# Residual stream kept transposed and shifted: features on partitions between layers, fewer transposes, two products that hold weights

## The chip, the cores and the metric

The kernel runs on one core of a Trainium2 chip. The metric is the device time of one execution in microseconds (us). The engines of the core work side by side, each through its own queue in order: TensorE (PE in the profile, with its weight loads as PEld), VectorE (DVE), ScalarE (ACT), GpSimd (POOL) and the DMA queues (SP is the one used here). They meet only at semaphores.

## The reference, cut to what matters

Everything is float32. There are 8 sequences of 256 tokens with 128 features. A first stage adds a small gated mixing with a context to `x`. Its layer norm then goes through six layers; each has local attention (16 heads of 64, windows of 32 tokens that see themselves and the window before) and a gated feed-forward part:

```python
def shift_tokens(t):                     # upper 64 features come from the token before
    a, s = jnp.split(t, 2, -1)
    s = jnp.pad(s, ((0, 0), (1, 0), (0, 0)))[:, :-1]
    return jnp.concatenate([a, s], -1)
...
for i in range(DEPTH):                   # DEPTH = 6
    x = attn_layer(shift_tokens(x), Wqkv[i], q_scale[i], k_scale[i], Wo[i]) + x
    x = ffn_layer(shift_tokens(x), ln_g[i], ln_b[i], W1[i], b1[i], W2[i], b2[i]) + x
```

`attn_layer` makes q, k and v (128 to 3 x 1024 features), normalizes q and k over each head, turns them by rotary tables, attends in windows and projects 1024 features back to 128 with `Wo`. `ffn_layer` is a layer norm, a product with `W1` (128 to 2 x 341), `a * gelu(gate)`, and a product with `W2`. The output is `x + tanh(g) * result`.

## The kernel before, in words

One unit of work is a **batch** m: one sequence in one layer, 48 in all (`NBL`), ordered layer by layer. Each engine runs the same loop `for n in range(NBL + 4): step(n)`, and a step is a list written out by hand in which each entry is a piece of one batch: `qkv(n, i)` belongs to the newest batch, `turn(n - 1, g)` to the one before, `attend(n - 2, ...)` and `project(n - 3, ...)` to older ones. So four or five batches are in flight, and the order on each engine is the order of its list; semaphores only hold an entry back. 44 steps (n = 4 to 47) are full; the first ones and the last four hold fewer entries.

What a batch goes through, with the engine and its line in the profile:

- `turn_y` (PE, L421): two transposes of the residual stream `Y`, which lies with tokens on partitions, into the bank M1; `evac_y` (ACT, L652 and L653) copies them to `YT` with features on partitions, the upper half one token further (that is the shift).
- `qkv` (PE, L442): 12 products with 512 columns (`CHUNKS`), into two banks KB in turn. For 8 of them ACT squares the bank (L745), and then VectorE reads it twice (`rope`, L884 and L887); four are values that ACT copies (`evac_v`, L737). A bank is written again when its last reader is through.
- `squares_sum` (DVE, L898), `clamp` (POOL, L1053), `roots` (ACT, L659 to L663), `add` and `scale` (POOL, L1060 and L1071) make q and k; `turn` (PE, L456) transposes them in eight groups of four into TQ, and `evac_turned` (ACT, L722) copies them out.
- `sims` (PE, L478): q times k in tiles of 64 x 32, for each half of the sequence in four parts of 16 products; then `maxima` and `shifts` (DVE, L919, L928), `exps` (ACT, L729), `sums` and `inverse_sums` (DVE), `norm` (POOL, L1046), `turned` (DVE, L869), eight DMAs on SP (`places`).
- `attend` (PE, L508): tiles of 64 x 64, 16 products each for (r, phase), copied by `evac_o` (ACT, L714) to `OTS`. Before, `attend(., 1, 1)` is cut into two halves.
- `project` (PE, L522): for each of two token tiles, 8 products with a slice of `OTS` held as weights and 128 columns of `Wo` streamed; `add_heads` (DVE, L862) adds the stream and writes `YC`.
- `shifted` (PE, L533, L534): two products with a shift and a carry matrix for the upper half of the features; `low_half` and `high_half` (ACT, L676, L682) put `XS` together; `stats` (DVE, L908, L912), `inverse_deviation` (POOL, L1036 to L1040), `normalize_xs` (ACT, L691), `turn_xn` (PE, L542), `evac_xn` (ACT, L699).
- `ffn_in_mm` (PE, L557) in three pieces of two products with 256 columns, `gelu` (ACT, L707), `gated` (DVE, L948); `ffn_out_mm` (PE, L571): for each token tile three products of 128 columns with `U` held as weights; `add_ffn` (DVE, L956) writes the new `Y`, which `turn_y` of the next layer reads.

PSUM is full: KB0, KB1, TQ and SP with two banks each, M0, M1.

Of the kernel before, what the change touches and what calls it, by code (L numbers as in the profile page):

```python
# [12 lines left out]
NB = 8  # L13
# [26 lines left out]
PARTS = [(0, 12), (12, 16)]  # L40


def flamingo_kernel(nc, x, ctx, g_xattn, g_ffn, wqkv, q_scale, k_scale, wo, ln_g, ln_b, w1, b1, w2, b2,
                    c_cos, c_sin, c_mask, c_ident, c_shift, c_carry, out):
# [4 lines left out]
    with ExitStack() as es:  # L49
# [26 lines left out]
        shift = sb("shift", [P, P])  # L76
        carry = sb("carry", [P, P])
# [24 lines left out]
        YC = sb("YC", [P, 2, TILES, D])  # L102
        XS = sb("XS", [P, TILES, D])
# [13 lines left out]
        CTX = T2[:, 0:4, :].rearrange("p a n -> p (a n)").rearrange("p (k d) -> p k d", d=D)  # L117
        QS = QT[:, 0:3, :].rearrange("p a n -> p (a n)").rearrange("p (l n) -> p l n", l=DEPTH)
# [11 lines left out]
        M0t = M0[:, 0:TILES * D].rearrange("p (t d) -> p t d", t=TILES)  # L130
# [31 lines left out]
        yt_ready = sem("yt_ready")  # L162
# [43 lines left out]
        y_ready = sem("y_ready")  # L206
        o_ready = sem("o_ready")
# [31 lines left out]

        block = es.enter_context(nc.Block())  # L240
# [3 lines left out]
        def _(sp):  # L244
# [11 lines left out]
            sp.dma_start(shift[:, :], c_shift).then_inc(const_in, 16)  # L256
            sp.dma_start(carry[:, :], c_carry).then_inc(const_in, 16)
# [65 lines left out]
        def _(pe):  # L323
# [35 lines left out]

            pe.wait_ge(ident_in, 16)  # L360
# [5 lines left out]
            pe.wait_ge(const_in, 16 * 5)  # L366
# [776 lines left out]
```

## Time and profile before

| | |
|---|---|
| median of 3 runs | 1561.26 us (1559.97 to 1563.44) |
| the profiled execution: its own time | 1562.88 us |
| its span, from the first to the last instruction | 1561.1 us |
| PE busy | 96% |
| DVE busy | 85% |
| ACT busy, POOL busy | 74%, 74% |
| TensorE clock granted, mean | 0.99 |

The busy shares are means over the whole span, start and end included. "Chain" in the profile is the sequence of work that ended last, followed backwards from the last instruction, each time to what released it. A float32 product is two instructions in the trace (x16 for eight products), a transpose is one. Rows of the timeline overlap: the end of a matmul is modelled and lies some 0.16 us behind the start of what comes next, so that the time that a piece of work takes from an engine is read from its start to the start of the next piece.

### The profile page before, as it was taken

How to read it: one execution, taken by the hardware profiler on the slowest of the kernel's cores; microseconds unless marked ns; L12 is line 12 of the kernel's file. 1: busy time of each engine (PE TensorE's matmuls, PEld its weight loads, DVE VectorE, ACT ScalarE, POOL GpSimd, SP SyncE). 2: the span in 40 equal slices, each digit the busy share in tenths (PEclk: the TensorE clock that was granted, in tenths of full speed). 3: DMA queues.
4: the chain of work that ended last, by engine and by line, in shares of the span. 5: the costliest groups of instructions: out<-in, count | busy, mean ns of one | idle time of the engine just before them, and what ended most of it. 6: DMA issues, size and time to landing. Idle time of an engine off the chain costs nothing.

```text
span 1561.1 us, 56985 instructions
## 1 busy us (share of the span) xinstructions
PE 1503.8 (96%) x24322; PEld 1027.7 (66%) x24322; DVE 1319.9 (85%) x2181; ACT 1147.4 (74%) x1938; POOL 1150.5 (74%) x1158
## 2 busy tenths in 40 slices
PE   5779999999999999999999999999999999999986
PEld 4346666666666676676667666666666666666664
DVE  7688888888888888888888888888888888888862
ACT  3467777777777777777777777777777777777762
POOL 4867877878787777778777877878787777878750
PEclk9899999999999999999999999999999999999998
DMA  7011111211131121113111211211131121112111
GB/s 213 1 28 42 39 29 27 53 28 41 46 74 41 28 51 43 41 41 79 28 28 43 64 42 40 67 28 28 47 73 41 41 52 28 28 27 53 28 33 47
DMA packets 50867, 70.67 MB, mean 45 GB/s; under 512 B 9396, under 2 KB 24504, under 8 KB 50616
## 3 DMA queue, kind: packets, MB, share of 16 engines
q1 hardware_dynamic: 48072, 64.41, 17.6%
q8 instruction: 193, 3.16, 0.9%
q10 hardware_dynamic: 2544, 2.62, 0.5%
q14 instruction: 58, 0.48, 0.1%
HBM read 18.77 MB, written 1.05 MB: 13 GB/s over the span
## 4 chain that ended last, share of the span: by engine, by line
PE 92%; DVE 2%; issue 2%; POOL 2%; ACT 2%; DMA 1%; SPq 0%; POOLq 0%; ACTq 0%; DVEq 0%
PE KB L442 33%; PE TQ L456 11%; PE M L522 10%; PE TQ L508 10%; PE SP L478 10%; PE M L557 9%; PE M L571 4%; PE M L533 1%; PE M L542 1%; PE M L421 1%; DMA gates<-in_g_ffn 1%; POOL PB L1046 1%; PE M L534 1%; POOL T L1060 0%; PE SP L344 0%
## 5 line engine op out<-in xcount | busy, mean ns | idle before, releaser
L442 PE MATMUL KB<-Wqkv,YT 128*128 128x512 f32 x1152 | 610.2, 619 | 15.0 <-ACT YT L653 10.7
L1060 POOL TENSOR_TENSOR T<-T 128x512 f32<-128x512 f32 x384 | 480.7, 1274 | 0.8 <-DVE T L887 0.7
L1071 POOL TENSOR_TENSOR T<-T,RN 128x512 f32<-128x512 f32 x384 | 388.6, 1044 | 93.3 <-ACT RN L663 93.3
L884 DVE TENSOR_TENSOR T<-KB,TA 128x512 f32<-128x512 f32 x384 | 261.9, 682 | 101.7 <-ACT SQ L745 97.3
L745 ACT ACTIVATE SQ<-KB 128x512 f32<-128x512 f32 x384 | 229.2, 597 | 103.3 <-PE KB L442 101.2
L898 DVE TENSOR_REDUCE SSQ<-SQ 128x8 f32<-128x512 f32 x384 | 254.9, 675 | 46.5 <-ACT SQ L745 46.5
L887 DVE TENSOR_TENSOR T<-KB,TB 128x512 f32<-128x512 f32 x384 | 260.7, 679 | 0.0
L456 PEld LDWEIGHTS TQ<-ident,T 128*128 128x128 f32 x1536 | 181.7, 142 | 110.7 <-issue 81.5
L442 PEld LDWEIGHTS KB<-Wqkv,YT 128*128 128x128 f32 x1152 | 181.7, 191 | 74.4 <-issue 25.2
L456 PE MATMUL TQ<-ident,T 128*128 128x128 f32 x1536 | 219.9, 276 | 3.9 <-ACT OTS L714 2.4
L478 PEld LDWEIGHTS SP<-KT,QT 64*32 64x32 f32 x12288 | 128.8, 105 | 129.2 <-issue 89.1
L1046 POOL TENSOR_TENSOR PB<-PB,RS 128x1024 f32<-128x1024 f32 x96 | 182.7, 1903 | 38.8 <-DVE RS L941 38.7
L508 PEld LDWEIGHTS TQ<-PW,V 64*64 64x64 f32 x6144 | 136.7, 133 | 99.2 <-issue 86.7
L522 PE MATMUL M<-Wo,OTS 128*128 128x128 f32 x1536 | 186.8, 275 | 0.6 <-issue 0.5
L508 PE MATMUL TQ<-PW,V 64*64 64x96 f32 (+1 forms) x6144 | 182.2, 245 | 4.7 <-DMA PW<-PT 4.4
L522 PEld LDWEIGHTS M<-Wo,OTS 128*128 128x128 f32 x1536 | 182.4, 192 | 5.8 <-ACT OTS L714 1.7
L478 PE MATMUL SP<-KT,QT 64*32 64x64 f32 x12288 | 167.9, 224 | 4.9 <-ACT KT L722 3.2
L557 PE MATMUL M<-XNT,W 128*128 128x256 f32 (+1 forms) x576 | 159.2, 400 | 1.9 <-DVE U L948 1.3
L919 DVE TENSOR_REDUCE NMX<-SP 128x16 f32<-128x1024 f32 x96 | 117.1, 1220 | 41.1 <-PE SP L478 41.1
L737 ACT ACTIVATE V<-KB 128x512 f32<-128x512 f32 x192 | 113.2, 590 | 44.9 <-PE KB L442 44.9
L722 ACT ACTIVATE KT<-TQ 128x512 f32<-128x512 f32 x192 | 114.6, 597 | 34.9 <-PE TQ L456 34.1
L557 PEld LDWEIGHTS M<-XNT,W 128*128 128x128 f32 (+1 forms) x576 | 95.7, 179 | 48.3 <-issue 23.1
(75 smaller groups left out, 1750.8 us busy)
## 6 DMA issues: line engine op xcount, KB each, us to landing
PW<-PT SPq DMA_DIRECT2D x336, 128.0 KB
Wqkv<-in_L_ffn_Wqkv SPq DMA_DIRECT2D x15, 512.0 KB, 4.7
Wo<-in_L_ffn_Wo SPq DMA_DIRECT2D x6, 512.0 KB, 4.8
PW<-PT SPq DMA_DIRECT2D x48, 64.0 KB
W<-in_L_ffn_W SPq DMA_DIRECT2D x6, 341.0 KB
Wqkv<-in_L_ffn_Wqkv ACTq DMA_DIRECT2D x3, 512.0 KB, 9.3
T<-in_ctx ACTq DMA_DIRECT2D x4, 256.0 KB, 6.3
X<-in_x SPq DMA_DIRECT2D x4, 256.0 KB, 5.8
```

The source lines that it names most:

```text
L442: mm(KB[i % 2][:, :], YT[:, t * P:(t + 1) * P], Wqkv[:, layer(n) % 2, c * CH:(c + 1) * CH], start=True, stop=True).then_inc(chunk_mm, 1)
L456: last = tr(TQ[:, g % 2, k * P:(k + 1) * P], T1[:, (8 * m + g) % T1S, k * P:(k + 1) * P], ident[:, :])
L478: last = mm(SP[WIN * w:WIN * w + WIN, a, blk, :], QT[rows, blk, c:c + WIN], KT[rows, blk, c:c + 2 * WIN], start=False, stop=True, skip_gro ...
L508: last = mm(o.rearrange("p (w q) -> p w q", q=WIN), V[rows, m % 3, t, h * DH:(h + 1) * DH], PW[rows, t, 0:columns, i, :], start=(phase + p ...
L522: last = mm(M0t[:, t, :], OTS[:, blk, t * P:(t + 1) * P], Wo[:, layer(m) % 2, blk, :], start=(blk == 0), stop=(blk == BLK - 1))
L557: last = mm(HB[c][0:fn, half * SEQ:(half + 1) * SEQ], W1[:, layer(q) % 2, half * FF + f0:half * FF + f0 + fn], XNT[:, :], start=True, stop ...
L745: f(SQ[:, i % SQS, :], KB[k % 2][:, :], ACT.Square).then_inc(sq_done, 1)
L884: tt(T1[:, (8 * n + i) % T1S, :].rearrange("p (k d) -> p k d", k=HPC), raw.rearrange("p (k d) -> p k d", k=HPC), wide(TA[:, layer(n):layer ...
L887: tt(T2[:, (8 * n + i) % T2S, :].rearrange("p (k s d) -> p k s d", k=HPC, s=2), raw.rearrange("p (k s d) -> p k s d", k=HPC, s=2)[:, :, :: ...
L898: dve.tensor_reduce(SSQ[:, t, c // 2, (c % 2) * HPC:(c % 2 + 1) * HPC], SQ[:, i % SQS, :].rearrange("p (k d) -> p k d", k=HPC), AX_X, ALU. ...
L1060: tt(v, v, T2[:, (8 * n + i) % T2S, :], ALU.add).then_inc(added, 1)
L1071: tt(v, v, wide(r.rearrange("p (h a) -> p h a", a=1), 2, DH), ALU.mult).then_inc(qk_ready, 1)
```

## The change

The residual stream no longer lies with tokens on partitions. It is stored as `YF`, features on partitions, [128, 8, 257], with the upper 64 features one token further, so that `qkv` reads it as it stands. Column 0 of the upper half is zero.

- `project` holds `Wo` as weights and streams `OTS`: 8 products of 256 columns, 4 for each half r of the heads, so the result has features on partitions. `ffn_out_mm` holds `W2` and streams `U`: 3 products of 256 columns.
- `add_heads` writes `XS` (features on partitions, shifted), and `add_ffn` writes `YF`, each in two instructions of 64 partitions: the lower half of the features, and the upper half one column further.
- `turn_y` and `evac_y` go from the loop (they stay once for each of the 8 sequences before it, the last two inside steps 0 and 1). `shifted`, `low_half` and `high_half` go. In their place `turn_xs` transposes `XS` (two transposes), and `stats` and `normalize_xs` read it in M1.
- At the end, four `turn_out` of four transposes bring the stream back, `finish` reads them in PSUM, and the output leaves in four parts.
- All the lists of `step` are in a new order, which begins at another place of the pipeline (`qkv(., 7)` to `qkv(., 11)` of a batch now stand in the next step's list), and in `CHUNKS` the last value chunk comes before the sixth q/k chunk.

```diff
-CHUNKS = [..., (0, 4), (0, 5), (1, 4), (1, 1), (1, 5), (1, 2), (1, 3)]
+CHUNKS = [..., (0, 4), (0, 5), (1, 4), (1, 5), (1, 1), (1, 2), (1, 3)]
...
             def project(m, r):
+                pe.wait_ge(ot_evac, 2 * m + r + 1)
...
+                    if live(m - 1):
+                        pe.wait_ge(u_done, 3 * (m - 1) + 2)
...
-                for blk in range(BLK):
-                    last = mm(M0t[:, t, :], OTS[:, blk, t * P:(t + 1) * P], Wo[:, layer(m) % 2, blk, :],
+                for blk in range(4 * r, 4 * r + 4):
+                    last = mm(M0[:, 0:SEQ], Wo[:, layer(m) % 2, blk, :], OTS[:, blk, :],
                               start=(blk == 0), stop=(blk == BLK - 1))
...
-            def shifted(q):
+            def turn_xs(q):
                 pe.wait_ge(yc_ready, q + 1)
...
-                mm(fx, shift[:, :], YC[:, q % 2, :, D // 2:D], start=True, stop=False, skip_group_check=True)
-                mm(fx[:, 1, :], carry[:, :], YC[:, q % 2, 0, D // 2:D], start=False, stop=True,
...
+                for t in range(TILES):
+                    last = tr(M1[:, t * P:(t + 1) * P], XS[:, q % 2, t * P:(t + 1) * P], ident[:, :])
...
-                for t in range(TILES):
-                    for k in range(len(FC)):
-                        last = mm(M0t[:, t, :], U[0:rows, k, t * P:(t + 1) * P], W2[0:rows, layer(q) % 2, k, :],
+                for k in range(len(FC)):
+                    last = mm(M0[:, 0:SEQ], W2[0:rows, layer(q) % 2, k, :], U[0:rows, k, :],
...
-                tt(YC[:, m % 2, :, :], M0t, Y[:, batch(m), :], ALU.add).then_inc(yc_ready, 1)
+                tt(XS[LO, m % 2, 0:SEQ], M0[LO, 0:SEQ], YF[LO, m % NB, 0:SEQ], ALU.add)
+                tt(XS[HI, m % 2, 1:SEQ + 1], M0[HI, 0:SEQ], YF[HI, m % NB, 1:SEQ + 1], ALU.add).then_inc(yc_ready, 1)
...
-                tt(Y[:, batch(q), :], M0t, YC[:, q % 2, :, :], ALU.add).then_inc(y_ready, 1)
+                tt(YF[LO, q % NB, 0:SEQ], M0[LO, 0:SEQ], XS[LO, q % 2, 0:SEQ], ALU.add)
+                tt(YF[HI, q % NB, c:c + SEQ], M0[HI, 0:SEQ], XS[HI, q % 2, 1:SEQ + 1], ALU.add).then_inc(y_ready, 1)
...
-                    last = dve.bn_stats(BS[:, t, :], XS[:, t, :])
+                    last = dve.bn_stats(BS[:, t, :], M1[:, t * P:(t + 1) * P])
```

The new list of TensorE, one entry after another, with qkv(n, 0) as the place from which the prediction counts: turn(n-2, 7), qkv(n-1, 7), sims(n-2, 1, 1 to 3), qkv(n-1, 8), qkv(n-1, 9), ffn_in_mm(n-4, 0), qkv(n-1, 10), ffn_in_mm(n-4, 1), attend(n-3, 1, 0), qkv(n-1, 11), attend(n-3, 1, 1), ffn_in_mm(n-4, 2), project(n-3, 0), qkv(n, 0), project(n-3, 1), turn(n-1, 0), qkv(n, 1), turn(n-1, 1), turn(n-1, 2), qkv(n, 2), turn_xs(n-3), sims(n-1, 0, 0), turn(n-1, 3), qkv(n, 3), turn(n-1, 4), sims(n-1, 0, 1 to 3), turn(n-1, 5), turn(n-1, 6), qkv(n, 4), ffn_out_mm(n-4), turn_xn(n-3), attend(n-2, 0, 0), sims(n-1, 1, 0), attend(n-2, 0, 1), qkv(n, 5), qkv(n, 6).

**TensorE around the projection.** Rows of a full step in the queue of TensorE, from the last ffn piece (out of `W`, with 85 rows) over the projection (out of `OTS` and `Wo`) to the second group of transposes of `T`. Before:

```order
L557 MATMUL M<-XNT,W 85x256 x2
L522 MATMUL M<-Wo,OTS 128x128 x8
L421 MATMUL M<-ident,Y 128x128 x2
L522 MATMUL M<-Wo,OTS 128x128 x8
L442 MATMUL KB<-Wqkv,YT 128x512
L456 MATMUL TQ<-ident,T 128x128 x4
L442 MATMUL KB<-Wqkv,YT 128x512
L456 MATMUL TQ<-ident,T 128x128 x8
```

and now:

```order
L581 MATMUL M<-XNT,W 85x256 x2
L544 MATMUL M<-OTS,Wo 128x256 x4
L443 MATMUL KB<-Wqkv,YF 128x512
L544 MATMUL M<-OTS,Wo 128x256 x4
L474 MATMUL TQ<-ident,T 128x128 x4
L443 MATMUL KB<-Wqkv,YF 128x512
L474 MATMUL TQ<-ident,T 128x128 x8
```

The two halves of the projection hold 16 products of 128 columns before and 8 of 256 now, the first `qkv` of the next batch stands between them, and the transposes of `Y` are gone.

**TensorE in the second half of the scores.** Rows of the same queue around the last parts of `sims` (out of `KT` and `QT`, small tiles) of one batch. Before:

```order
L442 MATMUL KB<-Wqkv,YT 128x512
L478 MATMUL SP<-KT,QT 32x64 x32
L442 MATMUL KB<-Wqkv,YT 128x512
L478 MATMUL SP<-KT,QT 32x64 x32
L442 MATMUL KB<-Wqkv,YT 128x512
L542 MATMUL M<-ident,XN 128x128 x2
```

and now:

```order
L443 MATMUL KB<-Wqkv,YF 128x512 x2
L474 MATMUL TQ<-ident,T 128x128 x4
L443 MATMUL KB<-Wqkv,YF 128x512
L496 MATMUL SP<-KT,QT 32x64 x48
L443 MATMUL KB<-Wqkv,YF 128x512 x2
L581 MATMUL M<-XNT,W 128x256 x2
```

Two runs of small tiles with a full-size product between them have become one run of three parts; the fourth part stands between two pieces of `attend` elsewhere.

**VectorE from the head sum to the first maxima.** Rows of VectorE's queue: the sum of the projection and the stream, `rope` (two rows each), the statistics, and the maxima. Before:

```order
L898 TENSOR_REDUCE SSQ<-SQ 128x8
L862 TENSOR_TENSOR YC<-M,Y 128x256
L884 TENSOR_TENSOR T<-KB,TA 128x512
L887 TENSOR_TENSOR T<-KB,TB 128x512
```

and now:

```order
L973 SCALAR_TENSOR_TENSOR U<-M,B,G 85x256
L887 TENSOR_TENSOR XS<-M,YF 64x256
L888 TENSOR_TENSOR XS<-M,YF 64x256
L910 TENSOR_TENSOR T<-KB,TA 128x512
L913 TENSOR_TENSOR T<-KB,TB 128x512
L933 BN_STATS BS<-M 128x6 x2
L937 BN_AGGR MV<-BS 128x2 x2
L924 TENSOR_REDUCE SSQ<-SQ 128x8
L910 TENSOR_TENSOR T<-KB,TA 128x512
L913 TENSOR_TENSOR T<-KB,TB 128x512
L944 TENSOR_REDUCE NMX<-SP 128x16
```

One row of 128 partitions has become two of 64, and the statistics now stand one `rope` behind it; before they stood some four `rope` and both passes over the first scores later.

## Rows read from the trace of the kernel before

**Rows 1.** Page of the profile, chain that ended last, shares by engine.

```profile
PE 92%; DVE 2%; issue 2%; POOL 2%; ACT 2%; DMA 1%; SPq 0%; POOLq 0%; ACTq 0%; DVEq 0%
```

**Rows 2.** Two full steps: length, busy us of PE, PEld, DVE, ACT, POOL.

```profile
698.15:728.68 30.53, 30.53 (x506) 20.88 (x505) 26.79 (x44) 23.68 (x40) 23.44 (x23) 1.00 0.21 52
148.60:179.10 30.50, 30.50 (x505) 20.86 (x504) 26.76 (x44) 23.67 (x40) 23.43 (x23) 1.00 0.16 35
```

**Rows 3.** Timeline of PE in one full step: start, us, work.

```profile
699.93 0.38 PE L421 MATMUL M<-ident,Y 128*128 128x128 f32 x2
700.15 1.95 PE L522 MATMUL M<-Wo,OTS 128*128 128x128 f32 x16
701.94 1.02 PE L442 MATMUL KB<-Wqkv,YT 128*128 128x512 f32 x2
702.80 0.60 PE L456 MATMUL TQ<-ident,T 128*128 128x128 f32 x4
...
709.63 1.02 PE L442 MATMUL KB<-Wqkv,YT 128*128 128x512 f32 x2
710.58 0.46 PE L478 MATMUL SP<-KT,QT 64*32 64x64 f32 x32
710.97 0.88 PE L508 MATMUL TQ<-PW,V 64*64 64x96 f32 x32
711.77 0.49 PE L533 MATMUL M<-YC,shift 128*128 128x128 f32 x2
...
712.36 0.89 PE L508 MATMUL TQ<-PW,V 64*64 64x96 f32 x32
713.18 1.60 PE L571 MATMUL M<-W,U 128*128 128x128 f32 x12
714.62 1.04 PE L456 MATMUL TQ<-ident,T 128*128 128x128 f32 x8
...
723.95 0.56 PE L508 MATMUL TQ<-PW,V 64*64 64x96 f32 x16
724.44 1.13 PE L557 MATMUL M<-XNT,W 128*128 128x256 f32 x4
725.50 0.56 PE L508 MATMUL TQ<-PW,V 64*64 64x96 f32 x16
...
727.81 1.03 PE L557 MATMUL M<-XNT,W 128*85 128x256 f32 x4
728.68 0.50 PE L522 MATMUL M<-Wo,OTS 128*128 128x128 f32 x3
```

**Rows 4.** Timeline of DVE in the same step.

```profile
705.43 0.41 DVE L862 TENSOR_TENSOR YC<-M,Y 128x256 f32<-128x256 f32 x1
705.76 0.68 DVE L884 TENSOR_TENSOR T<-KB,TA 128x512 f32<-128x512 f32 x1
...
711.23 1.22 DVE L919 TENSOR_REDUCE NMX<-SP 128x16 f32<-128x1024 f32 x1
712.48 1.22 DVE L928 TENSOR_TENSOR PB<-SP,NMX 128x1024 f32<-128x1024 f32 x1
713.62 0.68 DVE L884 TENSOR_TENSOR T<-KB,TA 128x512 f32<-128x512 f32 x1
...
714.81 0.68 DVE L898 TENSOR_REDUCE SSQ<-SQ 128x8 f32<-128x512 f32 x1
```

**Rows 5.** Groups by line and shape: mean length of a VectorE operation with 85 partitions.

```profile
L948 DVE SCALAR_TENSOR_TENSOR U<-M,B,G 85x256 f32<-85x256 f32 x48 | 23.1, 480 | 3.9 <-ACT G L707 1.6
```

**Rows 6.** Timeline of ACT and POOL in the same step.

```profile
703.00 0.60 ACT L745 ACTIVATE SQ<-KB 128x512 f32<-128x512 f32 x1 [0.30 <-PE KB L442]
...
716.25 0.22 POOL L1036 TENSOR_SCALAR NMR<-MV 128x2 f32<-128x2 f32 x1 [2.06 <-DVE MV L912]
...
717.72 0.19 POOL L1040 TENSOR_TENSOR NMR<-NMR,RV 128x2 f32<-128x2 f32 x1
```

**Rows 7.** Timeline of PE in the filling of the pipeline.

```profile
60.75 2.08 PE L442 MATMUL KB<-Wqkv,YT 128*128 128x512 f32 x2 [4.17 <-ACT YT L653]
```

More of the change, by code:

```diff
@@ L238, in either, with bank_read @@
                     return
+        def bank_read(eng, n, i):
+            if i < 0:
+                n, i = n - 1, i + len(CHUNKS)
+            if not live(n):
+                return
+            if CHUNKS[i] in ROPES:
+                eng.wait_ge(rope_done, 8 * n + ROPES.index(CHUNKS[i]) + 1)
+            else:
+                eng.wait_ge(v_evac, 4 * n + VALUES.index(CHUNKS[i]) + 1)
         block = es.enter_context(nc.Block())
@@ L358, in mixed, with turn_y @@
                 last.then_inc(f_o, 1)
+            def turn_y(b):
+                if not 0 <= b < NB:
+                    return
+                pe.wait_ge(y_ready, b + 1)
+                after(pe, yf_in, b - 1)
+                for t in range(TILES):
+                    last = tr((M0, M1)[b % 2][:, t * P:(t + 1) * P], Y[:, b * TILES + t, :], ident[:, :])
+                last.then_inc(xt_mm, 1)
             pe.wait_ge(ident_in, 16)
@@ L371, in step @@
             def step(n):
+                turn(n - 2, 7)
+                qkv(n - 1, 7)
+                sims(n - 2, 1, 1)
+                sims(n - 2, 1, 2)
+                sims(n - 2, 1, 3)
+                qkv(n - 1, 8)
+                qkv(n - 1, 9)
+                ffn_in_mm(n - 4, 0)
+                qkv(n - 1, 10)
+                ffn_in_mm(n - 4, 1)
+                attend(n - 3, 1, 0)
+                qkv(n - 1, 11)
+                attend(n - 3, 1, 1)
+                ffn_in_mm(n - 4, 2)
                 project(n - 3, 0)
-                turn_y(n)
+                qkv(n, 0)
                 project(n - 3, 1)
-                qkv(n, 0)
                 turn(n - 1, 0)
@@ L611, in step @@
             def step(n):
-                evac_y(n)
+                square(n - 1, 5)
+                exps(n - 2, 1)
+                gelu(n - 4, 0)
+                square(n - 1, 6)
+                gelu(n - 4, 1)
+                square(n - 1, 7)
+                evac_o(n - 3, 1)
+                gelu(n - 4, 2)
+                roots(n - 1)
                 premask(n - 1, 0)
@@ L690, in normalize_xs @@
                 for t in range(TILES):
-                    last = f(XN[:, t, :], XS[:, t, :], ACT.Identity, bias=NMR[:, t:t + 1], scale=RV[:, t:t + 1])
+                    last = f(XN[:, t, :], M1[:, t * P:(t + 1) * P], ACT.Identity, bias=NMR[:, t:t + 1], scale=RV[:, t:t + 1])
                 last.then_inc(xn_ready, 1)
```

310 lines of the change are left out of this document (147 added, 163 removed).

## Prediction, made before the changed kernel had run

> **What bounds the kernel now.** The chain of the page comes first: 92% of it is TensorE, no other engine has more than 2% [rows 1]. Then two full steps by windows, 18 steps apart: each lasts 30.5 us, and PE is busy for all of it; DVE is busy 26.79 us, ACT 23.68, POOL 23.44, with a granted clock of 1.00, the 2.4 GHz level [rows 2]. 18 steps of 30.53 us are also the distance of the two windows, so the step is steady. A full step is the queue time of TensorE and nothing else; the other engines wait inside it, DVE 3.74 us. What is taken from TensorE's queue in a full step is therefore gained, 44 times over (n = 4 to 47), until another engine's round needs longer than TensorE's.
>
> The timeline of PE is to be read by starts [rows 3]. `turn_y` takes 700.15 - 699.93 = 0.22 us, eight products of the projection 1.79 us (0.224 each), a `qkv` before full-size work 0.86 us, but 0.95 us before small tiles (709.63 to 710.58). So the change to small tiles costs 0.09 us. A pair of ffn products of 256 columns takes 0.87 us where full-size work stands on both sides (727.81), and 1.06 us between two pieces of `attend` (724.44): both changes together cost 0.19 us, one 0.09 to 0.10.
>
> **The change on TensorE, for one full step.**
> - `turn_y` goes: -0.22 us.
> - `shifted` takes 712.36 - 711.77 = 0.59 us, with a change of tile size on each side; without these 0.40. `turn_xs` is two transposes like `turn_y`, 0.22: -0.18.
> - `project`: 16 products of 128 columns, 3.58 us, become 8 of 256. I price one at 0.87 / 2 = 0.435 us, from the pair of the ffn at 727.81: 3.48, so -0.10. Holding the other operand saves nearly nothing, as streamed columns stay 2048.
> - `ffn_out_mm`: 714.62 - 713.18 = 1.44, less 0.10 for standing behind `attend`, is 1.34; three products of 256 columns are 1.31: -0.03.
> - Runs of small tiles: the list before has nine (sims parts 0 and 1; part 2; part 3 with the first `attend`; the second `attend`; sims of the second half in two runs; three pieces of `attend`). The new list has six (part 0; parts 1 to 3; `attend`, part 0 of the second half, `attend`; parts 1 to 3; two of `attend`). Three fewer at 0.19: -0.57. This comes from the new order and is the largest term.
> - The cut `attend`: half of it takes 724.44 - 723.95 = 0.49 us, a whole one 711.77 - 710.97 = 0.80. Whole again: -0.18.
>
> Sum: -1.28 us; a step of 30.53 becomes 29.25 us. Times 44: -56 us.
>
> The Trainium skill (TensorEngine Tiling (Array Packing), Key Properties) says that changing the tiling mode, not merely the tile, drains TensorE. By that rule, the trace agrees: 0.09 us at each such change, and its sum is the -1.28 us above. Without such a cost the change would bring -0.71 us in a step.
>
> If the shorter list of changes of tile size brings nothing, only products and columns count: -0.71 us in a step, -31 us in all, the second case below.
>
> **VectorE.** The two sums take 0.33 us each by starts (705.43 to 705.76) and are 0.41 long [rows 4]. Each becomes two instructions of 64 partitions with the same 256 columns. No row shows one; the nearest with part of the partitions has 85 and is 0.48 long [rows 5]. Bounds for each sum: +0.33 if two follow each other as closely as full ones, +0.63 if each takes 0.48 and nothing overlaps (0.96 - 0.33). Below nothing is excluded, since the columns stay. I take no overlap at the length of the full sum: 0.82 - 0.33 = +0.49, +1.0 for both. The statistics read PSUM in place of SBUF; `add_ffn` and `add_heads` read PSUM at the normal length, so I take nothing. VectorE then has 26.79 + 1.0 = 27.8 us of work in a step of 29.25: 1.45 us are left for waits.
>
> The Trainium skill (VectorE: DVE Perf Modes, Two Vector instructions with no wait between them) has a rule that speaks against the halves: an instruction whose operands start in another quadrant of 32 partitions than those of the one before is held until all earlier ones have finished. By that rule each upper half and the instruction behind it lose their overlap; the sum would be as above, without it VectorE would have 27.5 us of work. The trace of before has no such pair in a full step.
>
> Are 1.45 us enough? I walk the new list from `qkv(n, 0)` at 0, with starts from rows like those shown. A square begins 0.20 us after its product ends and lasts 0.60 (702.80 to 703.00 [rows 3, 6]); a `rope` takes 1.2 us (713.62 to 714.81), maxima 1.25, shifts 1.14 [rows 4]. TensorE ends the first scores (parts 1 to 3) at 9.5 us and the second ones at 19.3. Between them VectorE does maxima, shifts, two `rope`, one sum over scores, `add_ffn`, the reciprocal and four square sums, 9.4 us, and waits some 0.4. From there to the next first maxima are 19.4 us for the other 18.4, so about 1.0 us of waits fit. In that stretch nothing else makes VectorE wait: it comes to `rope(n, 0)` at 2.5 us, after the square (2.3, since ACT has `roots` and the masking first). Its lateness is taken up before the next maxima and is not handed to TensorE: `qkv(n, 2)` needs `rope(n, 0)` at 4.8 and gets it at 3.8.
>
> **The closest places on TensorE.** `sims(n-1, 0, 0)` starts at 5.9 and needs the third `evac_turned`, which ACT ends at 5.7. `turn(n-1, 6)` starts at 10.0 and needs `scale(6)`. That stands on POOL behind `inverse_deviation`, which takes 717.72 + 0.19 - 716.25 = 1.66 us [rows 6], and this waits for `stats`, now early: `turn_xs` ends at 5.9, `stats` at 6.9, POOL is through with both at 9.7. 0.3 us are left. The SP queue has `turned` at 2.5 us and the values of `attend` wanted at 12.9; the eight DMAs need some 7 us. `project` waits for `gated(., 1)` with 1 us left. ACT loses `evac_y` and the two half copies, so it is no rival.
>
> **Ends.** In the filling, TensorE waits 4.17 us for `evac_y`, which stands behind `roots` [rows 7]. `qkv(1, 0)` no longer waits there, but the turns behind it still wait for `roots`: I take -2 us of these 4.17 (bounds 0 and -4). The 16 transposes of the prologue lie beside VectorE's work there. At the end there are 16 transposes instead of none, of which only the last four (two `turn_y`, 0.44) and the second halves of two sums (0.8) are in the chain, against `shifted` and a copy saved: +1.
>
> The sum against the profiled execution's own time: 1562.9 - 56 - 2 + 1 = 1505.9. It is 1.6 us above the median of the runs, so about **1504**, which I round to **1505 us**.
>
> **Rivals.**
> 1. The order is as good as walked: 1505, own range 1497 to 1517 (terms of 1.45 to 1.0 us in the step, from a cheaper 256-column product and a fourth change that proves free, to waits of 0.1 to 0.3 us at the two closest places). 0.65.
> 2. Only products and columns count, or an equal part of the gain goes into small waits: -0.71 in a step, 1561 - 31 = 1530, with cases around it from 1517 to 1550. For it: three runs of small tiles are long now, and the load of their first weights may wait for what they need. Against it: the 1.06 us between two `attend` is plain. 0.22.
> 3. VectorE becomes the bound and keeps the waits of before: 27.8 + 3.74 = 31.5 us in a step, +1.0 times 44, about 1606. The mechanism is one: `maxima` in VectorE's queue waits for the last part of `sims`, the `rope` behind it frees KB too late, and `qkv(n, 5)` waits. It decides once VectorE waits over 30.53 - 27.8 = 2.7 us in a step; I find 1.4. For it: VectorE would be 95% busy, and three engines feed it. Against it: the walk, and 1.6 us between the end of `rope(n, 3)` (13.2) and `qkv(n, 5)` (15.0). 0.08.
> 4. The transposes that go were hidden and the chain moves to POOL or DMA, so that nothing changes: POOL's 23.4 us leave no reason. 0.02. Better than 1497: 0.03.
>
> What a measurement can tell from no change is about 0.2%, 3 us. Faster 0.89, same 0.02, slower 0.09. The range reaches from 1496 to 1535 and leaves out a third of case 2 and all of case 3.
>
> **What would show it.** PE busy through a full step of 29.2 to 29.4 us; `project` at 3.48 us in its two pieces; `qkv` between two full-size entries at 0.86; six changes into small tiles; VectorE busy 27.6 to 28.1 us in the step with its waits in front of the two maxima. I am wrong if PE shows waits for the third `evac_turned`, for `scale(6)`, or in front of `qkv(n, 5)`, or if the halves take over 0.5 us each.

## The result and the profile after

The changed kernel takes 1489.59 us (1486.62 to 1492.59, 4 runs) against 1561.49 (1559.97 to 1563.44, 4 runs) before: a ratio of 0.9539, 95% interval 0.9513 to 0.9565. I had forecast 1505 with a range from 1496 to 1535. The direction and what bounds the kernel were right; the measured time lies 15 us below the forecast and outside its range, at the fast end. The profiled execution took 1492.6 us of its own time, 70.3 less than the one of before. In the filling the wait of 4.17 us [rows 7] is now 2.69, but TensorE's first `qkv` also starts 2 us later (41.04 instead of 39.00 us), and the first `turn` then waits 1.16 us more for `scale`: it starts at 63.40 us where it started at 62.62.

The page of the kernel after, its chain by engines (answers to [rows 1]), then two full steps by windows, with the columns of [rows 2]:

```profile
PE 91%; DVE 3%; POOL 2%; ACT 2%; issue 1%; DMA 1%; SPq 0%; POOLq 0%; DVEq 0%; ACTq 0%
```

```profile
148.51:177.39 28.88, 28.88 (x480) 19.64 (x479) 27.56 (x46) 22.55 (x37) 23.51 (x24) 1.00 0.17 37
698.87:727.85 28.98, 28.98 (x479) 19.78 (x478) 27.55 (x46) 22.56 (x37) 23.51 (x24) 1.00 0.23 55
```

PE is still busy throughout and the granted clock is still 1.00. VectorE now works 27.56 us in 28.88. The two steps differ, which those of before did not: most of the steady steps last 28.88 us by the starts of the projection, some 28.98 to 30.5, and their mean is 28.99. The comparison below is for a step of 28.88, so 1.65 us less than 30.53, where I had 1.28.

Timeline of PE in that step, kernel after (answers to [rows 3]); read it by starts:

```profile
148.51 1.89 PE L544 MATMUL M<-OTS,Wo 128*128 128x256 f32 x8
150.24 1.02 PE L443 MATMUL KB<-Wqkv,YF 128*128 128x512 f32 x2
151.09 1.89 PE L544 MATMUL M<-OTS,Wo 128*128 128x256 f32 x8
152.82 0.60 PE L474 MATMUL TQ<-ident,T 128*128 128x128 f32 x4
...
154.99 1.02 PE L443 MATMUL KB<-Wqkv,YF 128*128 128x512 f32 x2
155.85 0.38 PE L557 MATMUL M<-ident,XS 128*128 128x128 f32 x2
156.16 0.45 PE L496 MATMUL SP<-KT,QT 64*32 64x64 f32 x32
156.55 0.66 PE L474 MATMUL TQ<-ident,T 128*128 128x128 f32 x4
...
158.43 1.17 PE L496 MATMUL SP<-KT,QT 64*32 64x64 f32 x96
159.53 1.11 PE L474 MATMUL TQ<-ident,T 128*128 128x128 f32 x8
160.48 1.02 PE L443 MATMUL KB<-Wqkv,YF 128*128 128x512 f32 x2
161.34 1.46 PE L594 MATMUL M<-U,W 128*128 128x256 f32 x6
162.64 0.38 PE L565 MATMUL M<-ident,XN 128*128 128x128 f32 x2
...
175.63 0.89 PE L528 MATMUL TQ<-PW,V 64*64 64x96 f32 x32
176.46 1.09 PE L581 MATMUL M<-XNT,W 128*85 128x256 f32 x4
177.39 1.89 PE L544 MATMUL M<-OTS,Wo 128*128 128x256 f32 x8
```

`project` is 1.73 + 1.73 us, `ffn_out_mm` 1.30, `turn_xs` 0.31 with the way into small tiles. Three parts of the scores take 1.10 us. These rows of before, which I had not used, show what that is to be held against:

```profile
704.97 1.13 PE L442 MATMUL KB<-Wqkv,YT 128*128 128x512 f32 x2
705.94 0.60 PE L456 MATMUL TQ<-ident,T 128*128 128x128 f32 x4
706.47 0.86 PE L478 MATMUL SP<-KT,QT 64*32 64x64 f32 x64
707.26 0.66 PE L456 MATMUL TQ<-ident,T 128*128 128x128 f32 x4
```

Two parts take 0.79 us there and one takes 0.39 [rows 3]. The third part of a run thus costs 0.31 us only. `qkv(n, 2)` takes 0.97, where a `qkv` with full-size work on both sides takes 0.86. VectorE's last read of its bank ends at 704.92, 0.05 us before this `qkv` starts, so the extra 0.11 is most likely a wait that its start hides; no run tests that alone.

By starts, the whole step adds up as follows (us):

| work | before | after | |
|---|---|---|---|
| project | 3.57 | 3.46 | -0.11 |
| turn_y | 0.22 | - | -0.22 |
| shifted, after: turn_xs | 0.59 | 0.31 | -0.28 |
| ffn_out | 1.44 | 1.30 | -0.14 |
| qkv, 12 pieces | 11.29 | 10.78 | -0.51 |
| scores, 8 parts | 3.15 | 2.98 | -0.17 |
| attend | 3.41 | 3.26 | -0.15 |
| ffn_in, turns, turn_xn | 6.86 | 6.79 | -0.07 |

Timelines of DVE and of POOL in the same step, kernel after (answers to [rows 4] and [rows 6]):

```profile
153.94 0.46 DVE L973 SCALAR_TENSOR_TENSOR U<-M,B,G 85x256 f32<-85x256 f32 x1
154.33 0.40 DVE L887 TENSOR_TENSOR XS<-M,YF 64x256 f32<-64x256 f32 x1
154.75 0.43 DVE L888 TENSOR_TENSOR XS<-M,YF 64x256 f32<-64x256 f32 x1
155.21 0.69 DVE L910 TENSOR_TENSOR T<-KB,TA 128x512 f32<-128x512 f32 x1
...
156.93 0.25 DVE L937 BATCH_NORM_AGGREGATE MV<-BS 128x2 f32<-128x6 f32 x2
...
159.64 1.23 DVE L944 TENSOR_REDUCE NMX<-SP 128x16 f32<-128x1024 f32 x1 [0.70 <-PE SP L496]
...
169.38 1.23 DVE L944 TENSOR_REDUCE NMX<-SP 128x16 f32<-128x1024 f32 x1 [0.38 <-PE SP L496]
```

```profile
157.27 0.22 POOL L1065 TENSOR_SCALAR NMR<-MV 128x2 f32<-128x2 f32 x1
...
158.89 1.04 POOL L1100 TENSOR_TENSOR T<-T,RN 128x512 f32<-128x512 f32 x1
```

The halves of a sum take 0.88 us from 154.33 to 155.21. The only waits of VectorE of any size lie ahead of its two maxima, 1.1 us together. GpSimd ends `scale(6)` at 159.93, and the first transpose of `turn(n-1, 6)` starts at 160.02. (The eight transposes of turns 5 and 6 begin at 159.53 and take 0.95 us, 0.08 more than eight others in the step; 0.05 of it is the way out of small tiles, as in `turn(n-1, 3)`, 0.49 against 0.44.)

### The profile page after: what moved, and what is told of

The parts are those of the page before. It is cut to its first block, busy times and chain, and to the rows that moved or that the text cites. A ratio compares the mean times of both kernels' runs of the same rounds, so it can differ in the third digit from the quotient of the medians.

```text
span 1490.8 us, 54535 instructions
## 1 busy us (share of the span) xinstructions
PE 1436.3 (96%) x23106; PEld 973.6 (65%) x23106; DVE 1358.4 (91%) x2280; ACT 1099.9 (74%) x1762; POOL 1154.6 (77%) x1158
## 4 chain that ended last, share of the span: by engine, by line
PE 91%; DVE 3%; POOL 2%; ACT 2%; issue 1%; DMA 1%; SPq 0%; POOLq 0%; DVEq 0%; ACTq 0%
PE KB L443 34%; PE TQ L474 12%; PE M L544 10%; PE TQ L528 10%; PE SP L496 10%; PE M L581 9%; PE M L594 4%; POOL T L1100 1%; PE M L565 1%; PE M L557 1%; DMA gates<-in_g_ffn 1%; ACT SQ L771 0%; PE SP L350 0%; DVE T L910 0%; DVE T L913 0%
## 5 line engine op out<-in xcount | busy, mean ns | idle before, releaser
L443 PE MATMUL KB<-Wqkv,YF 128*128 128x512 f32 x1152 | 594.0, 612 | 13.6 <-DVE T L913 12.1
L443 PEld LDWEIGHTS KB<-Wqkv,YF 128*128 128x128 f32 x1152 | 189.2, 191 | 91.2 <-issue 55.5
L924 DVE TENSOR_REDUCE SSQ<-SQ 128x8 f32<-128x512 f32 x384 | 244.1, 667 | 0.7 <-ACT SQ L771 0.7
L474 PE MATMUL TQ<-ident,T 128*128 128x128 f32 x1536 | 224.7, 279 | 5.3 <-POOL T L1100 3.8
L748 ACT ACTIVATE QT<-TQ 128x512 f32<-128x512 f32 x192 | 114.4, 596 | 103.7 <-PE TQ L474 103.6
L544 PE MATMUL M<-OTS,Wo 128*128 128x256 f32 x768 | 181.0, 379 | 0.0
L528 PE MATMUL TQ<-PW,V 64*64 64x96 f32 (+1 forms) x6144 | 171.4, 244 | 1.7 <-issue 1.0
L544 PEld LDWEIGHTS M<-OTS,Wo 128*128 128x128 f32 x768 | 145.8, 190 | 40.8 <-issue 21.5
L496 PE MATMUL SP<-KT,QT 64*32 64x64 f32 x12288 | 158.9, 224 | 4.5 <-ACT SP L708 2.8
L581 PE MATMUL M<-XNT,W 128*128 128x256 f32 (+1 forms) x576 | 153.2, 390 | 2.5 <-DVE U L973 2.3
```

The costliest lines, as they stand in the source:

```text
L443: mm(KB[i % 2][:, :], YF[:, n % NB, t * P:(t + 1) * P], Wqkv[:, layer(n) % 2, c * CH:(c + 1) * CH], start=True, stop=True).then_inc(chunk_ ...
L474: last = tr(TQ[:, g % 2, k * P:(k + 1) * P], T1[:, (8 * m + g) % T1S, k * P:(k + 1) * P], ident[:, :])
L496: last = mm(SP[WIN * w:WIN * w + WIN, a, blk, :], QT[rows, blk, c:c + WIN], KT[rows, blk, c:c + 2 * WIN], start=False, stop=True, skip_gro ...
L528: last = mm(o.rearrange("p (w q) -> p w q", q=WIN), V[rows, m % 3, t, h * DH:(h + 1) * DH], PW[rows, t, 0:columns, i, :], start=(phase + p ...
L544: last = mm(M0[:, 0:SEQ], Wo[:, layer(m) % 2, blk, :], OTS[:, blk, :], start=(blk == 0), stop=(blk == BLK - 1))
L581: last = mm(HB[c][0:fn, half * SEQ:(half + 1) * SEQ], W1[:, layer(q) % 2, half * FF + f0:half * FF + f0 + fn], XNT[:, :], start=True, stop ...
```

## The experiments

All medians stand beside runs of the kernel before on the same chip (1562 to 1564 us). "Step" is the most frequent distance of two projections in the trace, "mean" that of all steady ones.

**after_again** is the changed kernel once more.

> The changed kernel once more, as the measure for the runs beside it. A full step in its trace lasts 28.98 us, 1.55 less than before, and the four runs of it lie between 1486.6 and 1492.6 us. Expected: ratio to the kernel before 0.952 to 0.957, and the same 28.98 us in a full step.

Measured: 1488.15 us (1486.81 to 1491.67), ratio 0.9526 (0.9512 to 0.9541); step 28.88, mean 29.01.

### Which part brings it

**layout_old_order**: the changed layout, products and VectorE halves, with the list of before.

```
 def step(n):
-    turn_y(n)
     project(n - 3, 1)
     ...
-    shifted(n - 3)
+    turn_xs(n - 3)
```

> The new layout alone: YF, XS in halves, projection and last ffn product with held weights, turn_xs, no turn_y and evac_y, but all lists of step, CHUNKS and the cut attend as before, with nine runs of small tiles in a step. Theory A (the time is TensorE's queue: what the layout takes from it, and a price for every change of tile size, which only the order changes): 0.22 + 0.18 + 0.12 + 0.04 = 0.56 us less in a step by the rows of both traces, 29.97 us, 25 us in all, about 1536. Rival B (the layout does it all, and the order only follows it): near the changed kernel, 1490 to 1500. Rival C (VectorE with 1 us more work limits the old order): 1550 or more.

Measured: 1542.61 us, ratio 0.9872 (0.9855 to 0.989); step 29.99. Theory A held. The layout gives 0.54 us a step, and my terms for it sum to 0.53. What is left, 29.99 to 28.88 or 1.11 us, is the new order (on all engines, with `CHUNKS` and the whole `attend`). I had 0.75. By starts the places of the layout give 0.60 (project 0.12, `turn_y` 0.22, `turn_xs` 0.22, `ffn_out_mm` 0.04), and turns 1 and 2 give 0.06 of it back: they start at 721.90 in the step from 716.18 to 746.17 and take 0.93 us, where they took 0.87 before. The extra 0.1 us of `qkv(n, 2)` has moved to `qkv(n, 1)`. Both are gone with the new order. The mean of all steady steps is 30.10 here. The new order with the old layout was not tried.

**narrow**: the 256-column products of `project` and `ffn_out_mm` in two of 128 again.

```
-last = mm(M0[:, 0:SEQ], Wo[...], OTS[:, blk, :], ...)
+for t in range(TILES):
+    last = mm(M0[:, t * P:(t + 1) * P], Wo[...], OTS[:, blk, t * P:(t + 1) * P], ...)
```

> The changed kernel with project and ffn_out_mm in products of 128 columns again (16 and 6 in place of 8 and 3), the weights still those of Wo and W2 and the result the same. By the rows of both traces the projection is 3.57 us with 128 columns and 3.45 with 256, the ffn product 1.34 and 1.30. Theory A: +0.16 us in a step, 7 us in all, about 1497, ratio to the changed kernel 1.005. Rival (holding weights is what brings the time): +20 us or more.

Measured: 1492.9 us, ratio 0.9559 (0.9541 to 0.9576); step 29.03, 0.15 more. Theory A, and my two terms for it were 0.13.

**two_more_turns**: each transpose of `turn_xs` twice.

```
-for t in range(TILES):
+for t in (0, 1, 0, 1):
     last = tr(M1[:, t * P:(t + 1) * P], XS[...
```

> The changed kernel with turn_xs doubled: four transposes in place of two, the second pair over the first. It is as much TensorE work as turn_y was. Theory A (TensorE's queue is the step): +0.22 us in a step, 10 us in all, about 1499. Rival (a transpose is hidden, another engine sets the step): no change, 1490.

Measured: 1496.2 us, step 29.08, 0.20 more: what I took for `turn_y` (0.22) nearly holds, and the added work shows nearly whole.

**whole_attend**: the kernel before with its cut `attend` in one piece.

```
-attend(n - 2, 1, 1, 0)
-ffn_in_mm(n - 3, 1)
-attend(n - 2, 1, 1, 1)
+attend(n - 2, 1, 1)
+ffn_in_mm(n - 3, 1)
```

> The kernel before with attend(n-2, 1, 1) in one piece ahead of ffn_in_mm(n-3, 1), in place of two halves around it. Theory A: the two halves take 0.49 us each and a whole one 0.80 (-0.18), and one run of small tiles fewer (-0.19): -0.37 us in a step, 16 us in all, about 1545. Rival B (only products and columns count, and the halves are long for another reason that stays): 1554 to 1561.

Measured: 1554.23 us, ratio 0.9946 (0.9932 to 0.996); step 30.32. At the place 0.36 us are gained, the cut's 0.18 and a run's 0.19 as I had them. But only 0.21 arrive, so that the median stands at the edge of what rival B allowed; the rows at the place decide for theory A. Timelines of PE and of ACT, kernel whole_attend:

```profile
726.52 1.95 PE L521 MATMUL M<-Wo,OTS 128*128 128x128 f32 x16
728.36 1.12 PE L441 MATMUL KB<-Wqkv,YT 128*128 128x512 f32 x2
729.32 0.60 PE L455 MATMUL TQ<-ident,T 128*128 128x128 f32 x4
```

```profile
727.93 0.38 ACT L652 ACTIVATE YT<-M 64x255 f32<-64x255 f32 x1
```

The second `project` takes 1.84 instead of 1.79 us and `qkv(n, 0)` 0.96 instead of 0.86: `evac_y` on ScalarE, which stands behind `roots`, ends at 728.31, and the `qkv` that reads `YT` starts at 728.36. The kernel before had a second limit just behind TensorE's queue, and the new layout takes it away with `YT`. I had no term for that.

### What a run of small tiles costs

**one_more_run** puts one piece of `qkv` into the three-part run of the scores; **more_runs** does that and also moves `turn(n-1, 5)` ahead of the last part of the first half.

```
 sims(n - 2, 1, 1)
+qkv(n - 1, 8)
 sims(n - 2, 1, 2)
 sims(n - 2, 1, 3)
-qkv(n - 1, 8)
```

> The changed kernel with one edit of order that adds a run of small tiles where nothing is late: one piece of qkv stands between the first and the second part of the three-part scores row. Theory A: what the place alone costs, one more leaving and entering of small tiles at 0.15 to 0.20 us, so the undisturbed step goes from 28.88 to 29.03 to 29.08 and the median to 1495 to 1498. Theory B: every run also costs an unhidden load or a wait of its neighbours, as more_runs had it (+1.01 us for two more runs, 0.55 of it at the places themselves): then +0.3 to +0.5 us, a step of 29.2 to 29.4 and a median of 1501 to 1510. If the long row of scores is what is held up now and then, the longer steps of the changed kernel should be fewer here and the mean step closer to the undisturbed one.

> The changed kernel with eight runs of small tiles in a step: qkv(n-1, 8) stands behind the first of the three parts of sims(n-2, 1), and turn(n-1, 5) ahead of sims(n-1, 0, 3). Nothing else. Theory A: 0.35 to 0.40 us more in a step, 29.35 us, 15 to 18 us in all, about 1506. Rival B (only products and columns count): no change, 1490. The maxima come up to 1 us later for VectorE in both halves; if that matters, more than 18 us.

Measured: one_more_run 1531.53 us, step 29.90 (+1.02); more_runs 1536.4 us, step 29.89 (+1.01). Both theories of either kernel fell. What came true is the remark for more_runs: it costs more than 18 us, so it matters that VectorE's maxima come later. The second run that more_runs adds costs nothing more in the step. Timeline of PE at the place, kernel one_more_run:

```profile
164.72 0.45 PE L496 MATMUL SP<-KT,QT 64*32 64x64 f32 x32
165.10 1.13 PE L443 MATMUL KB<-Wqkv,YF 128*128 128x512 f32 x2
166.16 0.86 PE L496 MATMUL SP<-KT,QT 64*32 64x64 f32 x64
166.95 1.12 PE L443 MATMUL KB<-Wqkv,YF 128*128 128x512 f32 x2
167.91 1.03 PE L581 MATMUL M<-XNT,W 128*128 128x256 f32 x4
```

From 164.72 to 167.91 are 3.19 us, and the same work in the changed kernel (1.10 + 1.82) takes 2.92. A run cut in two costs 0.27 us where it stands, not 0.19: 0.19 for the changes and 0.08 because scores apart are slower (0.38 + 0.79 against 1.10). The other 0.75 us of the 1.02 arise elsewhere; the next group of kernels shows where.

**fewer_runs**, **merge_scores** and **merge_attend** go the other way. merge_scores moves the first part of the scores to the other three, merge_attend moves `qkv(n-1, 11)` ahead of both `attend`, fewer_runs does both.

```
-sims(n - 1, 0, 0)
 turn(n - 1, 3)
 qkv(n, 3)
 turn(n - 1, 4)
+sims(n - 1, 0, 0)
 sims(n - 1, 0, 1)
```

> The changed kernel with four runs of small tiles in a step in place of six: qkv(n-1, 11) moved ahead of attend(n-3, 1, 0), so that both attend stand together, and sims(n-1, 0, 0) moved to the other three parts. Nothing else. Theory A (a change of tile size there and back costs 0.17 to 0.20 us): 0.35 to 0.40 us less in a step, 28.6 us, 15 to 18 us in all, about 1473. Rival B (only products and columns count): no change, 1490. Rival C (VectorE, busy 27.55 of 28.98 us, now sets the step): gain under half of it, above 1482, with TensorE waiting in front of a qkv.

> The changed kernel with one edit of order: the first part of the scores product stands with the other three, so a full step has five runs of small tiles instead of six, and one of them holds four parts of the scores. Two theories. A, a change between full-width and small-tile products costs and nothing else does: the step without disturbance falls from 28.88 by 0.15 to 0.20 us, to about 28.7, and the median to about 1481. B, what fewer_runs and the two runs of the changed kernel hint at: a long row of small tiles is now and then held up by 0.2 to 1.6 us where no semaphore is late. Then the undisturbed step falls as in A, but about a third of the steps show such a hold inside the row of four parts, the mean step stays between 28.9 and 29.2, and the median comes out at 1485 to 1500. If neither, the part moved behind its partners makes the maximum wait and the undisturbed step stays at 28.88.

> The changed kernel with one edit of order: the eleventh piece of qkv stands ahead of both attend products, not between them, so one run of small tiles goes and the two attend products follow each other. Theory A (only the changes cost): the undisturbed step falls by 0.15 to 0.20 us, to about 28.7, median about 1481. Theory B (the second attend follows its own scaling too closely, as in fewer_runs, where the pair took 1.80 us in one piece, while the attend products of the changed kernel took 0.80 and 0.82 apart from each other): a fall of 0 to 0.1 us, undisturbed step 28.8 to 28.9, median 1485 to 1492, and a wait of about 0.1 to 0.2 us ahead of the second attend. Holds of 0.2 us and more with no late semaphore should stay as rare as in the changed kernel, since this run has two products and the four-part row of scores is not made.

| kernel | median | ratio (interval) | step | mean |
|---|---|---|---|---|
| fewer_runs | 1499.97 | 0.9604 (0.9588 to 0.9621) | 28.84 | 29.30 |
| merge_scores | 1503.39 | 0.9617 (0.9601 to 0.9633) | 28.89 | 29.29 |
| merge_attend | 1487.3 | 0.9523 (0.95 to 0.9546) | 28.85 | 28.98 |

None of them lowers the undisturbed step by more than 0.04 us, and fewer_runs and merge_scores are 12 to 15 us longer than the changed kernel in all, by their irregular steps (below). Of fewer_runs theories A and B fell; rival C allows the time, but where it had TensorE wait in front of a `qkv`, the trace has a wait of 0.10 us in front of the second `attend` in all 44 steps. For merge_attend that is its theory B: `attend` twice in a row takes 1.79 us, 0.15 more than 0.81 + 0.83 apart. For merge_scores my first two theories both had the step fall, and it did not (the irregular third of the steps is as B had it): what the run saved went into the `qkv` and the turns beside it. Timeline of PE, kernel merge_scores:

```profile
156.58 1.13 PE L443 MATMUL KB<-Wqkv,YF 128*128 128x512 f32 x2
157.54 0.60 PE L474 MATMUL TQ<-ident,T 128*128 128x128 f32 x4
158.07 1.48 PE L496 MATMUL SP<-KT,QT 64*32 64x64 f32 x128
159.48 1.20 PE L474 MATMUL TQ<-ident,T 128*128 128x128 f32 x8
160.51 1.02 PE L443 MATMUL KB<-Wqkv,YF 128*128 128x512 f32 x2
```

`qkv(n, 3)` takes 0.96 (0.86 in the changed kernel) and turns 5 and 6 take 1.03 (0.95). So something other than TensorE's queue stands close behind it, at 28.85 to 28.9 us.

### The second loop

**whole_sums** adds in one instruction of 128 partitions in place of two halves. It leaves out the shift of the upper half, so that it computes another residual.

```
-tt(XS[LO, m % 2, 0:SEQ], M0[LO, 0:SEQ], YF[LO, ...], ALU.add)
-tt(XS[HI, m % 2, 1:SEQ + 1], M0[HI, 0:SEQ], YF[HI, ...], ALU.add)
+tt(XS[:, m % 2, 0:SEQ], M0[:, 0:SEQ], YF[:, m % NB, 0:SEQ], ALU.add)
```

> The changed kernel with add_heads and add_ffn as one instruction of 128 partitions each, without the shift by one token (so another function is computed). It takes from VectorE what the two halves added, some 0.5 us for each sum. Theory A (VectorE's round has waits left, TensorE sets the step): no change, 1490 within 3 us. Rival C (VectorE is the bound or close to it): up to 1.0 us less in a step, 1450 to 1480.

Measured: 1487.07 us, ratio 0.9518 (0.9502 to 0.9534); VectorE works 1317.9 us in place of 1358.4, and the step is 28.87 (theory A). So VectorE's work can shrink with no gain.

**pad6** adds six reductions of a constant to VectorE's step behind `turned(n-2, 1)`. **pad2_behind_turned** adds two at the same place, **pad2_before_maxima** two ahead of the first maxima.

```
 turned(n - 2, 1)
+pad(n)          # pad2_before_maxima: ahead of maxima(n - 1, 0)
...
+def pad(n):
+    for k in range(6):      # two in the other kernels
+        dve.tensor_reduce(PAD[:, k, :], cosc[...], AX_X, ALU.add)
```

> The changed kernel with work added on VectorE alone: six reductions of a constant per step (128 x 256 each, results read by nobody), about 2.0 us, behind the turned copies of a step. Theory A (VectorE is off the path that sets the step by 28.9 less 27.6 us of work, and the few waits that it must have use a part of that): the slack of about 1.2 us is used up and 0.6 to 0.9 us a step show, median 1515 to 1528, VectorE's work at about 29.6 us a step and PE waiting before attend, scores or turned pieces. Theory B (VectorE is on the path already in some part of the step): the whole 2.0 us show, +88 us, median about 1577. Theory C (the waits before VectorE's maxima and rope are no part of a loop and vanish, the work overlaps PE to the end): +0 to 0.3 us a step beyond what 29.6 of work against 28.88 requires, that is 0.7 us a step at the least if VectorE works without any gap.

> The changed kernel with two reductions of a constant on VectorE in each step (0.66 us by the spacing in pad6, results read by nobody), put right ahead of the first maxima of a step, where VectorE waits 0.69 us in an undisturbed step. Theory A (a second loop as long as TensorE's own queue: second maxima, VectorE without a pause to the statistics, inverse deviation and scaling on GpSimd, turned piece 6, TensorE to the last scores, second maxima again): this place lies outside the loop and the work falls into the wait, so the step stays at 28.88 to 28.95 us and the median at 1487 to 1491. Theory B (VectorE's whole queue is full, wherever one adds): +0.6 us a step, +26 us, about 1514.

> The same two reductions, but behind the turned copies, as in pad6, which lies in the stretch where VectorE does not pause between the second maxima and the statistics. Theory A (the second loop is as long as TensorE's queue): nearly all of the 0.66 us shows, an undisturbed step of 29.40 to 29.55 and a median of 1510 to 1518. Theory B (there is slack of 0.3 us or more and pad6 lost time in another way, since six of them push something over an edge): 29.2 us or less, a median below 1504.

| kernel | added, us | median | ratio (interval) | step |
|---|---|---|---|---|
| pad6 | 1.93 | 1578.19 | 1.0099 (1.0083 to 1.0116) | 30.85 |
| pad2_before_maxima | 0.65 | 1488.02 | 0.9518 (0.9503 to 0.9533) | 28.89 |
| pad2_behind_turned | 0.62 | 1518.9 | 0.971 (0.9695 to 0.9724) | 29.54 |

pad6 came out as its theory B, the two others as theory A. The same two instructions are free at one place and cost 0.66 us a step at the other. Timelines of DVE, POOL and PE, kernel pad2_behind_turned:

```profile
182.45 0.70 DVE L891 TENSOR_REDUCE PAD<-cosc 128x4 f32<-128x256 f32 x2
183.07 0.68 DVE L920 TENSOR_TENSOR T<-KB,TA 128x512 f32<-128x512 f32 x1
...
187.26 0.25 DVE L947 BATCH_NORM_AGGREGATE MV<-BS 128x2 f32<-128x6 f32 x2
```

```profile
187.60 0.23 POOL L1075 TENSOR_SCALAR NMR<-MV 128x2 f32<-128x2 f32 x1 [0.77 <-DVE MV L947]
...
189.23 1.04 POOL L1110 TENSOR_TENSOR T<-T,RN 128x512 f32<-128x512 f32 x1
```

```profile
189.48 0.66 PE L475 MATMUL TQ<-ident,T 128*128 128x128 f32 x4
190.32 0.66 PE L475 MATMUL TQ<-ident,T 128*128 128x128 f32 x4 [0.19 <-POOL T L1110]
...
198.51 1.17 PE L497 MATMUL SP<-KT,QT 64*32 64x64 f32 x96
```

The rows are the loop. The statistics end on VectorE, `inverse_deviation` and `scale(6)` follow on GpSimd, and only then may `turn(n-1, 6)` start on TensorE. From there TensorE goes without a pause to the last part of the scores. The second maxima wait for that part, and from them VectorE goes without a pause to the next statistics. What is put into this loop shows whole or nearly so: the two reductions (0.66 us for 0.62 of work), and in one_more_run the `qkv` of 0.86 us with its change of tiles, ahead of the last scores (1.02 for 1.13). There `turn(n-1, 6)` waits for `scale(6)` in 34 of the 44 steps, and in 37 of pad2_behind_turned, where it does so in one step of the changed kernel. Taken back from these kernels the loop of the changed one is 28.92 us long (pad6 and pad2_behind_turned, step less the added work) or 28.77 (one_more_run, 29.90 less the 1.13 us by which the last scores end later after the first); TensorE's own queue is 28.88. The two are equal to within some 0.15 us. That is why neither fewer runs nor less VectorE work helps alone. That both at once would help was not tried.

### The irregular steps

In merge_scores 13 of the 44 steps are 0.3 to 2.5 us too long. TensorE pauses inside a run of small tiles with no semaphore late. Timeline of PE in one such run, kernels merge_scores and merge_scores_light:

```profile
273.93 1.45 PE L496 MATMUL SP<-KT,QT 64*32 64x64 f32 x124
276.51 0.30 PE L496 MATMUL SP<-KT,QT 64*32 64x64 f32 x4 [1.13 <-issue]
```

```profile
270.95 1.45 PE L496 MATMUL SP<-KT,QT 64*32 64x64 f32 x124
272.92 0.30 PE L496 MATMUL SP<-KT,QT 64*32 64x64 f32 x4 [0.52 <-issue]
```

Five of the eight long pauses of merge_scores stand at the same instruction of the program in merge_scores_light (here with 4 products left), and two of the eight in the changed kernel. In each of the 16 pauses of these three kernels that I looked up, one packet of the instruction queue stands 2.0 to 2.8 us before the end of the pause. In the eight of merge_scores the copies of the probabilities had the DMA engines 68 to 100% busy in the quarter of a microsecond in which the packet stands. (Two more pauses of merge_scores, 0.5 and 0.7 us inside `attend`, and the longest of the changed kernel, 0.8 us, have such a packet too, but next to no copies around it.) **merge_scores_light** and **after_light** copy one head of sixteen and leave the other heads out of the second product.

```
-sp.dma_start(PW[..., column, :, :], PT[..., half, :, :])
+sp.dma_start(PW[..., column, 0:1, :], PT[..., half, 0:1, :])
```

> merge_scores with the eight copies of the probabilities per step cut to one head of sixteen, with the same number of transfers and the same waits; the other heads are left at zero, so the kernel leaves that part of the computation out. What it tells: in merge_scores each hold of 0.2 us and more inside small tiles has, 1.5 to 3 us before its end, one packet of the instruction queue while the copies keep the DMA engines 45 to 90% busy, and it comes at the same instruction of the program in every kernel. Theory A (instruction packets are late behind the copies): with light copies the holds go, the mean step falls from 29.29 to 28.9 us and the median from 1503 to about 1487. Theory B (the holds come from the length of the row of small tiles alone): mean step 29.2 to 29.3 and median about 1503 as before.

> The changed kernel with the same light copies (one head of sixteen, the rest left out). Theory A (late instruction packets behind the copies): its few holds go, mean step 28.89 instead of 29.00, median 1482 to 1485, and the runs lie closer together than the 5 us of the changed kernel. Theory B (no connection): 1487 to 1490.

Measured: merge_scores_light 1492.63 us, mean step 29.03 in place of 29.29, two thirds of the way to theory A; five pauses are 0.5 to 0.8 us at the same instructions where they were 1.0 to 1.4, and three of 1.15 to 1.53 us are gone. after_light 1487.17 us, mean 28.93 in place of 29.00; the median lies where theory B had it, and its ratio of 0.9512 (0.9499 to 0.9525) can't be told from that of after_again. So in merge_scores the copies make the pauses longer, which is shown, and for the changed kernel it is not. That the rest is TensorE waiting for its next 16 KB of instructions in a row that uses them up faster than elsewhere fits all the packets, but it is argued only. The irregular steps cost the changed kernel some 5 us in all, 28.99 less 28.88 times 44.

## Why the prediction was too slow

1. What bounds the kernel, and the gain through TensorE's queue in 44 steps: right. PE stays 100% busy in the step.
2. The layout's terms (`turn_y`, `turn_xs`, `project`, `ffn_out_mm`): -0.53 forecast, -0.54 measured. That it fits so closely is in part luck: the places themselves gave 0.60, and two turns that came out longer took 0.06 back (layout_old_order).
3. **The step that failed is the term "Runs of small tiles", -0.57, with "The cut attend", -0.18**: together -0.75 forecast, -1.11 measured, 16 us over 44 steps. The price of a change of tile size and the cut were sized right (0.36 at its place in whole_attend, with one run). What I missed in the runs: that scores in one run are themselves cheaper (0.31 us for a third part, not 0.39; -0.17 in the step), and that `qkv(n, 2)` of before held 0.11 us which I left in as work. The 0.06 of point 2 comes back with the order too. That leaves 0.02 us, which I can't assign. I had counted changes and put everything between them at nothing. The profiled execution is 13.3 us below the sum of 1505.9: 16.3 from the step (1.65 for 1.28) and 1.5 from the ends, less 4.8 for the irregular steps, for which I had no term, and a rounding.
4. VectorE: 27.8 us of work forecast, 27.56 measured. I had 0.82 us for the halves of a sum and they take 0.88, with no overlap between the two or with the next instruction. In busy time the halves add less: 40.5 us over the 96 sums in whole_sums, 0.42 each, where I had 0.49. By the rule that I had cited from the Trainium skill (VectorE: DVE Perf Modes, Two Vector instructions with no wait between them), the trace agrees: a sum of full width overlaps with the next instruction by 0.08 us [rows 4], a pair of halves by nothing.
5. "1.45 us are left for waits", and rival 3 that decides "once VectorE waits over 2.7 us": the time came out on my side, but this was the wrong way to ask. The waits of VectorE lie ahead of the maxima and help only what stands there: the first one took two reductions for nothing (pad2_before_maxima), the second was not tried, and work behind `turned` shows whole however much VectorE waits elsewhere. The place that was tight is the one I had at 0.3 us, `turn(n-1, 6)` and `scale(6)`; in the trace the margin is under 0.1.
6. The ends: -2.5 us from the two profiled executions (70.3 less 44 times 1.54), -1 forecast. The parts fit less well: the first full step's projection starts at 148.51 us and started at 148.58, so the filling gave 0.1 and not 2, and the end gave 2.4 where I had lost 1. But in after_again that place is at 146.53, so one execution of each kernel doesn't settle either term.

Rival 2, with -0.71 in a step, is refuted by layout_old_order: the products and columns alone, with the old list, are 0.54, and 1.11 come from the list. Rival 3 named the wrong place: with work added to VectorE, TensorE waits at `turn(n-1, 6)` and, in pad6, 0.88 us at `qkv(n, 2)` in every step, but not at `qkv(n, 5)`.

## What to carry to other kernels

Take the price of a run of one kind of product from rows that are as long as the new run. The price of one part is not that of the third in a row, and a "pure" row of the old trace can hold a wait that doesn't look like one. When one engine is 100% busy, look for the loop through the others that is nearly as long: sum its legs, since idle time of an engine does not tell whether work may be added, only its place does. The same added instructions at two places of that engine's list, as in the pad kernels, show whether a place lies in the loop.

## What I had not expected of the hardware

Scores in small tiles take 0.39, 0.79, 1.10 and 1.41 us for one to four parts in a row (the last in merge_scores, 158.07 to 159.48). Going into small tiles cost 0.09 us (`qkv`, 0.95 against 0.86), coming out 0.10 ahead of a `qkv` but 0.05 ahead of a turn (0.49 against 0.44). In merge_scores a long run of small tiles pauses at fixed instructions of the program, for 1.0 to 1.5 us with a packet of the instruction queue 2.0 to 2.8 us before the end; with the light copies five of these pauses are 0.2 to 0.8 us shorter and three are gone.
